# Depthwise convolution computed on VectorE instead of as four matmuls per half

## The edit

The convolution's matmuls become one projection per half (two matmuls in place of eight). ScalarE copies the projection to SBUF, with the last 96 columns also as the next tile's halo. VectorE multiplies and adds the four taps, for half 0 after the product of expert 1 and for half 1 after that of expert 2. ScalarE's silu of the result moves behind expert 3. The gate matmuls wait for the copy, and the width matmuls for the silu. The expansion of the older diagonal rows, `diagonals(k, 1)`, and the normalisation `norms_of(k + 2, p)` move from behind the product of expert 1 to the top of the turn, ahead of `weighted(k, p, 0)`. The routing steps are spread otherwise: 24 instead of 30 of 36 steps before the turn's last expert.

```diff
         pt = sb("pt", [P, 4, MQ])
         rstd = sb("rstd", [P, 2, MQ])
         xnT = sb("xnT", [P, 2, MT])
-        xrT = sb("xrT", [P, 2, HALO + MT])
+        xrT = sb("xrT", [P, MT])
+        xb = sb("xb", [P, 2, 2, HALO + MT])
+        acc = sb("acc", [P, 2, MT])
         th = sb("th", [P, MQ, E_ALL])
         r = {n: sb("r_" + n, [P, MQ, E_ALL]) for n in
              ("sig", "sc", "msk", "gt", "eq", "cum", "sel", "tw", "c", "r1")}
...
         g_out = sb("g_out", [P, MT])
 
         w_in = sb("w_in", [P, 2 * DI])
-        taps = sb("taps", [P, 4, DI])
-        conv_w = sb("conv_w", [P, 4, DI])
+        taps = sb("taps", [P, 2, 4])
         dtbc_w = sb("dtbc_w", [P, 2, DI + 2 * NS])
         b_dt = sb("b_dt", [P, DI])
         mask = sb("mask", [P, B])
...
             def conv(k, p, s):
                 pe.wait_ge(xrT_ok.sem, xrT_ok.at(k))
                 for c in range(2):
-                    for t in range(4):
-                        mm = pe.matmul(gu[:, s, c], conv_w[:, t, c * P:(c + 1) * P],
-                                       xrT[:, p, t * B:t * B + MT], start=(t == 0), stop=(t == 3))
+                    mm = pe.matmul(gu[:, s, c], w_in[:, c * P:(c + 1) * P], xrT[:], start=True, stop=True)
                 mm.then_inc(cv_ps.sem, 1)
 
             def gate_rows(k, p, s):
-                pe.wait_ge(xc_ok.sem, xc_ok.at(k))
+                pe.wait_ge(xb_ok.sem, xb_ok.at(k))
                 for q in range(MQ):
                     mm = pe.matmul(gu[:, s, q // 2, q % 2 * DI:(q % 2 + 1) * DI],
-                                   xrT[:, p, HALO + q * P:HALO + (q + 1) * P], w_in[:, DI:2 * DI],
+                                   xrT[:, q * P:(q + 1) * P], w_in[:, DI:2 * DI],
                                    start=True, stop=True)
                 mm.then_inc(gt_ps.sem, 1)
 
             def widths(k, i, s):
                 if i == 0:
+                    pe.wait_ge(xc_ok.sem, xc_ok.at(k))
                     pe.wait_ge(G_ok.sem, G_ok.at(k))
                 else:
                     pe.wait_ge(fq_ok.sem, fq_ok.at(k, 1))
...
                     spread(k, p, 0)
                 if has_routing(kk):
                     if kk == -1:
-                        pe.wait_ge(inner_w, 2)
+                        pe.wait_ge(inner_w, 1)
                     else:
                         pe.wait_ge(hb_ok.sem, hb_ok.at(k, 1))
                     conv(k1, p1, 1 - p)
...
         def _(act):
             g_ok.give(act)
             cT_ok.give(act)
-            act.wait_ge(inner_w, 2)
+            act.wait_ge(inner_w, 1)
 
             def main(k, p, j, b):
                 s = (p + j) % 2
...
                     main(k, p, 1, p)
                 if has_routing(kk):
                     act.wait_ge(cv_ps.sem, cv_ps.at(k1))
-                    act.wait_ge(xc_st.sem, xc_st.at(k1, 0))
-                    act.activation(xc[:, 0], gu[:, 1 - p, 0], ACT.Silu, bias=cols[:, 0:1])
-                    act.activation(xc[:, 1], gu[:, 1 - p, 1], ACT.Silu, bias=cols[:, 1:2]).then_inc(xc_ok.sem, 1)
+                    act.wait_ge(tapped.sem, tapped.at(k, 8))
+                    act.activation(xb[:, 1 - p, :, HALO:], gu[:, 1 - p], ACT.Copy)
+                    act.activation(xb[:, p, :, 0:HALO], gu[:, 1 - p, :, MT - HALO:], ACT.Copy).then_inc(xb_ok.sem, 1)
                 if has_experts(kk):
                     main(k, p, 2, p)
                 if has_routing(kk):
...
                                    ACT.Silu).then_inc(G_ok.sem, 1)
                 if has_experts(kk):
                     main(k, p, 3, p)
+                if has_routing(kk):
+                    act.wait_ge(tapped.sem, tapped.at(k1, 8))
+                    act.wait_ge(xc_st.sem, xc_st.at(k1, 0))
+                    act.activation(xc[:, 0], acc[:, 0], ACT.Silu, bias=cols[:, 0:1])
+                    act.activation(xc[:, 1], acc[:, 1], ACT.Silu, bias=cols[:, 1:2]).then_inc(xc_ok.sem, 1)
+                if has_experts(kk):
                     main(k, p, 4, p)
                 if has_routing(kk):
                     act.wait_ge(z_ok.sem, z_ok.at(k1, 2))
...
                     act.activation(g_out[:], py[:], ACT.Silu).then_inc(g_ok.sem, 1)
                 if has_norms(kk):
                     act.wait_ge(tp_r.sem, tp_r.at(k + 2))
-                    act.activation(xrT[:, p, HALO:], pf[:, 1], ACT.Copy)
-                    act.activation(xrT[:, 1 - p, 0:HALO], pf[:, 1, MT - HALO:MT], ACT.Copy).then_inc(xrT_ok.sem, 1)
+                    act.activation(xrT[:], pf[:, 1], ACT.Copy).then_inc(xrT_ok.sem, 1)
 
             turns(act, body)
             rows(MCH - 1, 0)
...
                 v.tensor_scalar(w_in[:], w_in[:], cols[:, 2:3], None, ALU.mult).then_inc(vset, 1)
                 v.wait_ge(vset, 1)
                 v.sem_inc(inner_w, 1)
-                v.tensor_tensor(conv_w[:], taps[:], w_in[:, 0:DI].unsqueeze(1).broadcast_to([P, 4, DI]),
-                                ALU.mult).then_inc(inner_w, 1)
+
+            def convolve(k, p, c):
+                if c == 0:
+                    v.wait_ge(xb_ok.sem, xb_ok.at(k))
+                    v.wait_ge(xc_ok.sem, xc_ok.at(k - 1))
+                v.tensor_scalar(acc[:, c], xb[:, p, c, 0:MT], taps[:, c, 0:1], None, ALU.mult).then_inc(tapped.sem, 1)
+                for t in range(1, 4):
+                    v.wait_ge(tapped.sem, tapped.at(k, 4 * c + t))
+                    v.scalar_tensor_tensor(acc[:, c], xb[:, p, c, t * B:t * B + MT], taps[:, c, t:t + 1], acc[:, c],
+                                           ALU.mult, ALU.add).then_inc(tapped.sem, 1)
 
             def multiplied(k, p, j, b):
 
...
                 if kk == -1:
                     inner_weights()
                 if has_experts(kk):
+                    diagonals(k, 1)
+                if has_norms(kk):
+                    norms_of(k + 2, p)
+                if has_experts(kk):
                     weighted(k, p, 0)
                 for j in range(1, NJ):
                     if has_experts(kk):
                         multiplied(k, p, j, 1 - p if j == 6 else p)
-                        if j == 1:
-                            diagonals(k, 1)
-                    if has_norms(kk) and j == 1:
-                        norms_of(k + 2, p)
                     if has_routing(kk):
+                        if j < 3:
+                            convolve(k1, 1 - p, j - 1)
                         if j == 3:
                             width_rows(k1, 0, 1 - p)
                         if j == 4:
...
                             clamped(k1)
                             drive_rows(k1, 1 - p)
                     if has_experts(kk):
-                        route((0, 9, 7, 5, 5, 1, 3, 0, 0)[j])
+                        route((0, 2, 3, 6, 6, 2, 4, 1, 0)[j])
                         weighted(k, p, j)
                 route(DCH + 1)
                 if has_routing(kk):
...
     w = lambda n: i["L0_attn_" + n]
     halves = lambda a: c(a.reshape(2, P, -1).transpose(1, 0, 2))
     out["w_in"] = c(w("W_in").T)
-    out["taps"] = c(np.broadcast_to(w("conv_w")[:, 0].T.reshape(1, -1), (P, 4 * DI)))
+    out["taps"] = halves(w("conv_w")[:, 0])
     out["a_log"] = c(np.repeat(w("A_log").T.reshape(4, 4 * DI), B, 0))
     out["out_w"] = halves(w("W_out").T)
     w_b = w("W_B").reshape(4, 4, DI).transpose(1, 0, 2).reshape(NS, DI)
```

More of the change, by code:

```diff
@@ L183, in expert_phase @@
         cv_ps = cnt("cv_ps", 1)
+        xb_ok = cnt("xb_ok", 1)
+        tapped = cnt("tapped", 8)
         xc_ok = cnt("xc_ok", 1)
@@ L237, in _ @@
                 sp.dma_start(dst[:], io[src]).then_inc(front_load, 16)
-            for dst, src in ((w_in[:], "w_in"), (taps[:].rearrange("p t c -> p (t c)"), "taps"),
+            for dst, src in ((w_in[:], "w_in"), (taps[:], "taps"),
                              (cols[:, 0:2], "conv_b"), (cols[:, 2:3], "norm_w"), (dtbc_w[:], "dtbc_w"),
@@ L288, in _ @@
             pool.memset(mhalf[:], -0.5).then_inc(consts, 1)
-            pool.memset(xrT[:, 0, 0:HALO], 0.0).then_inc(consts, 1)
+            pool.memset(xb[:, 0, :, 0:HALO], 0.0).then_inc(consts, 1)
             pool.wait_ge(consts, 6)
```

## The computation

```python
xn = x * jax.lax.rsqrt(var + 1e-06) * norm_w
proj = xn @ W_in.T
x_branch, gate = (proj[..., :D_INNER], proj[..., D_INNER:])
xc = conv_general_dilated(swapaxes(x_branch, 1, 2), conv_w, (1,), [(D_CONV - 1, 0)], feature_group_count=D_INNER)
xc = xc + conv_b[None, :, None]
xc = xc * jax.nn.sigmoid(xc)            # silu
dt = soft_clamp(jax.nn.softplus(xc @ W_dt.T + b_dt), 0.001, 0.1, 0.5)
Bp = xc @ W_B.T; Cp = xc @ W_C.T        # then the state scan
g = silu(moe(layernorm(x)))             # 16 routed experts and 2 shared, beside it
```

## The kernel as it stood

| | before |
|---|---|
| time, median of 3 | 2015.1 us |
| profiled execution, its time | 2014.17 us |
| its span | 2012.4 us |
| TensorE busy | 1685.2 us (84%) |
| VectorE busy | 1428.4 us (71%) |
| ScalarE busy | 1093.4 us (54%) |
| GpSimd busy | 774.7 us (38%) |
| turn of one tile in the expert phase | 44 us (two turns in the stretch from 330 to 418 us) |
| TensorE, VectorE, ScalarE busy in that stretch of 88 us | 82.77, 58.75, 35.09 us |
| granted TensorE clock in that stretch | 0.99 |

### Profiler output for the unedited kernel

The page is one execution under the profiler, slowest core; times in us unless marked ns, Lnnn a source line. Parts: engine busy times, 40 slices in busy tenths (PEclk is TensorE's granted clock), DMA queues, the critical chain, the costliest instruction groups (busy, mean ns, idle before and its releaser), DMA issues. The chain is left out here.

```text
span 2012.4 us, 33078 instructions
## 1 busy us (share of the span) xinstructions
PE 1685.2 (84%) x10712; PEld 997.6 (50%) x10712; DVE 1428.4 (71%) x2937; ACT 1093.4 (54%) x1773; POOL 774.7 (38%) x500
## 2 busy tenths in 40 slices
PE   4789999999899995888888988888889847777776
PEld 2444444544444442555555555555555536566552
DVE  2666676667666662878887688887877837877867
ACT  2333433334333333867777677876777725555533
POOL 1000100000000002868777677886867633343300
PEclk9899999999999997867777677886776868998988
DMA  4223233322332225545554355554454341221002
GB/s 133 94 97 128 101 118 117 109 99 99 120 120 105 94 89 126 142 119 132 131 132 131 102 135 146 136 137 127 127 136 113 83 123 43 63 61 44 22 1 84
DMA packets 257299, 212.11 MB, mean 105 GB/s; under 512 B 21440, under 2 KB 243648, under 8 KB 257184
## 3 DMA queue, kind: packets, MB, share of 16 engines
q1 hardware_dynamic: 257184, 210.69, 36.2%
HBM read 126.72 MB, written 83.89 MB: 105 GB/s over the span
## 5 line engine op out<-in xcount | busy, mean ns | idle before, releaser
L942 POOL TENSOR_TENSOR s_z<-s_a,s_dtb 128x1024 f32<-128x1024 f32 x256 | 595.8, 2364 | 8.9 <-DMA s_dtb<-dt 8.9
L967 PE MATMUL s_U<-s_dtx,s_bd 32*128 32x256 f32 x2048 | 363.7, 483 | 116.3 <-DVE s_h L1129 48.1
L1114 DVE TENSOR_TENSOR s_a<-s_h,s_dA 128x512 f32<-128x512 f32 x512 | 326.8, 678 | 41.6 <-ACT s_dA L1054 41.6
L967 PEld LDWEIGHTS s_U<-s_dtx,s_bd 32*128 32x128 f32 x2048 | 218.4, 227 | 243.0 <-issue 89.5
L1054 ACT ACTIVATE s_dA<-s_z 128x512 f32<-128x512 f32 x512 | 287.3, 593 | 90.3 <-DVE s_a L1114 84.0
L1129 DVE TENSOR_TENSOR s_h<-s_a,s_U 128x512 f32<-128x512 f32 x460 | 293.4, 678 | 2.5 <-PE s_U L967 2.3
L1046 ACT ACTIVATE s_z<-s_z 128x1024 f32<-128x1024 f32 x256 | 267.2, 1044 | 5.7 <-POOL s_z L942 5.7
L307 POOL TENSOR_SCALAR m_pt<-m_mv 128x4 f32<-128x4 f32 x16 | 3.7, 231 | 597.5 <-DVE m_mv L638 597.5
L513 ACT ACTIVATE m_sl<-m_gu 128x512 f32<-128x512 f32 x144 | 85.4, 593 | 202.2 <-PE m_gu L327 202.0
L326 PE MATMUL m_gu<-m_xnT,m_gate_w 128*128 128x512 f32 x288 | 155.8, 623 | 46.5 <-DVE m_hb L616 40.1
L1011 PE MATMUL s_Y<-s_h,s_cd 128*32 128x256 f32 x2048 | 183.7, 521 | 1.9 <-DVE s_h L1129 1.9
(11 more groups left out here) (188 smaller groups left out, 2546.7 us busy)
## 6 DMA issues: line engine op xcount, KB each, us to landing
bcd<-m_bcd SPq DMA_DIRECT2D x32, 1024.0 KB, 4.0
s_dtb<-dt SPq DMA_DIRECT2D x256, 128.0 KB, 2.9
s_dtx<-dtx SPq DMA_DIRECT2D x128, 128.0 KB, 3.0
s_bd<-bcd SPq DMA_DIRECT2D x128, 128.0 KB, 3.1
s_cd<-bcd SPq DMA_DIRECT2D x256, 64.0 KB, 2.8
xc<-m_xc SPq DMA_DIRECT2D x16, 512.0 KB, 2.7
G<-m_G SPq DMA_DIRECT2D x16, 512.0 KB, 2.9
dt<-m_dt SPq DMA_DIRECT2D x16, 512.0 KB, 3.0
```

What stands on the lines that cost most here:

```text
L942: pool.tensor_tensor(z[:, t % ZR].rearrange("p (n d) -> p n d", n=4), a16[:], dtb[:, j % RING, t % 4].unsqueeze(1).broadcast_to([P, 4, DI] ...
L967: mm = pe.matmul(U[:, t % 2, n // 2, n % 2 * DI:(n % 2 + 1) * DI], bd[r, s, q, n % 2 * P:(n % 2 + 1) * P], dtx[r, s, q], start=True, stop= ...
L1114: v.tensor_tensor(a[:, at], h[:, (t - 1) % HR, at], dA[:, at], ALU.mult).then_inc(v_ok.sem, 1)
```

## A guess before measuring

TensorE sets the pace; about 0.7 us saved per turn gives 10 us over 14 turns, first and last turns may add 4, less 3 for the clock leaves 11 us: 2004 us, range 1986 to 2020.

## Timing with the edit

The kernel now needs 2.3% more time.

The changed kernel takes 2056.9 us (median of 4 runs, 2039.9 to 2067.8); the kernel before, on the same chip, 2013.6 us. The ratio is 1.0233, with a 95% interval of 1.018 to 1.0286: 2.3% slower, where 0.5% faster was forecast. One execution of each kernel is profiled, and for the changed kernel it is the slowest of the four; times inside the kernel, such as the end of its first phase, come from that one execution.

The account below looks back on a forecast made before the run.

Parts of the forecast that it names:

- TensorE's work falls by 5.3 us a turn and most of it does not reach the end, because the convolution covered VectorE and GpSimd.: Convolution matmuls on TensorE: 7.03 us falls to 1.76 us, over 80 us in 16 tiles, mostly not gained at the end.
- From the last moments to the end of GpSimd's chain pass 3.9 us, and they stay.: At the turn's top: GpSimd's chain keeps its 3.9 us, and the diagonal rows' 2.29 us on VectorE fit into that gap.
- The terms of the sum are instruction times and waits.: Path to expert 2: GpSimd's chain to 341.9, normalisation to 344.0, weighting and product to 345.4, routing steps to 345.9.
- A half's taps take 2.4 us.: VectorE's taps before the widths: 0.35 + 3 x 0.63, with the gaps 2.4 us a half, from half of 1218 and 689 ns.
- 3 us in all for the clock.: Taken off the whole kernel's gain: 3 us for a clock that may fall after TensorE's new gaps.
- Expert 2 starts 12.6 us after the next tile's expert 0, the widths 21.2 us after it: In the turn: expert 2 starts at 345.9, about 2 us earlier; ScalarE's silu ends near 354.5, against 355.19 before.
- six more routing steps at 0.2 us: Small routing steps at the turn's end, 0.2 us each, add about half a microsecond, from 345.4 to 345.9.
- The strongest way to slower: the clock falls behind the new gap, 2024 us.: TensorE's 3 us idle lowers the clock; half-speed matmuls cost 1.5 us a turn, 23 us on 2001; slower had chance 0.16.

## Looking back

### Why the prediction was wrong

The change takes three quarters of the convolution's matmuls from TensorE and gives VectorE eight tap operations. The forecast was 2004 us, 0.7 us less in each turn; measured were 2056.9 us, with turns of 49.4 instead of 45.5 us. The main cause is two costs that the forecast did not have: VectorE's expansion of the diagonals, moved beside GpSimd's chain, holds up GpSimd's first operation until it ends (2.07 us in place of 0.23), and VectorE's lengthened loop is fetched again at each pass (four pauses of 2.9 us). Each lengthens the idle stretch in which TensorE has no convolution to run any more, and behind that stretch its clock falls. With both taken away (the diagonal expansion at the turn's top cut to 1 of 32 columns, which leaves that part of the scan's input out, and VectorE's loop written out) the kernel takes 1997.7 us, ratio to before 0.9957 (0.9924 to 0.9991), and its first phase ends 55.2 us earlier than in the changed kernel, which had lost 47.0.

- *TensorE's work falls by 5.3 us a turn and most of it does not reach the end, because the convolution covered VectorE and GpSimd.* Right (the matmuls hold it 1.88 us instead of 7.03, 5.2 us less). With all the moves but the eight matmuls kept, the ratio was 1.0005 (0.9974 to 1.0036) and the first phase ended 8.6 us later than before instead of 47.0, although GpSimd's first operation took 2.07 us there too.
- *From the last moments to the end of GpSimd's chain pass 3.9 us, and they stay.* This step failed first. The 2.29 us of the diagonals do fit the gap by their length, but they do not run beside GpSimd for nothing: its first operation took 2.07 us instead of 0.23 and ended with VectorE's instruction, and the chain took 5.8 us. With the diagonals cut small that operation was at 0.23 us again and the kernel took 2034.4 instead of 2056.9 us; the first phase ended 24.3 us earlier, which is 1.8 us times 13 or 14 turns. The Trainium skill, "SBUF — State Buffer", "Who interferes with whom", states that a VectorE instruction with two SBUF inputs contends with a GpSimd instruction that reads SBUF, and that the loser waits for the whole instruction; both inputs of the expansion lie in SBUF, and the trace agrees: GpSimd's operation ended 0.09 us after VectorE's.
- *The terms of the sum are instruction times and waits.* A term was missing, the fetch of instructions. VectorE's loop over two turns has 16 more operations; after the change VectorE stood 2.9 us at each of four loop starts, waiting for nothing that the profile shows, and 20 packets of instructions were fetched between 242 and 634 us where there had been 1. With VectorE's program written out the kernel took 2038.7 us, the pauses were gone although 8 packets were still fetched in that stretch, and the first phase ended 21.1 us earlier. The Trainium skill, "Runtime: NRT & Kernel Launch", "Instruction fetch mechanics", states that a taken branch whose target is outside the small instruction memory makes the engine wait for a DMA fetch; the trace agrees, with 20 fetches, five for each of the four pauses.
- *A half's taps take 2.4 us.* Mis-sized: 2.8 us (0.48 and three times 0.75, with the gaps), 0.8 us more in a turn. The forecast halved the times of instructions of double width, 689 and 1218 ns, and put down 0.35 and 0.63 (the halves are 0.34 and 0.61). This was not the loss: with the two costs away the taps are all still there and the kernel is 0.4% faster than before.
- *3 us in all for the clock.* Too little. TensorE's gap was forecast at 3 us and measured at 5.0, or 8.5 at a loop start, and behind it the clock fell to 0.50, for 3.4 us in an ordinary turn (416.6 to 420.0 us); none of 13 turns kept a mean of 1.00, where 8 had before the change. VectorE then waited 0.9 us for the matmuls. The projection run three times over, as a filler in the gap, kept the clock up and made an ordinary turn 46.7 instead of 47.7 us, but the total rose to 2066.9 us, since the same filler lengthened the first turns by 9.5 us, and the turns with a pause kept a gap of 5.0 to 5.2 us and their fall of the clock. That puts the fall at about 1 us in a turn. With the small diagonals it cost more: 2.8 us in the turn looked at, where expert 2 to the widths took 11.3 us at the lowered clock and 8.4 at the full one.
- *Expert 2 starts 12.6 us after the next tile's expert 0, the widths 21.2 us after it* (345.9 and 354.5 us against 333.3, in the turn of the kernel before that it started from). In the ordinary turn of the changed kernel it is 15.0 and 25.1 us. With the two costs gone it is 12.8 and 21.3 us at full clock, 0.2 and 0.1 us off. That is in part luck: the taps between the two points are 0.8 us longer than forecast, so some other term there was as much too long, and of six more routing steps at 0.2 us, 1.2 us in all, the sum had counted about 0.5 without a reason. A turn at full clock then takes 44.2 us against 44.7 before, 0.5 us less where 0.7 was forecast.
- *The strongest way to slower: the clock falls behind the new gap, 2024 us.* The mechanism was there, at about 1 us in an ordinary turn of the changed kernel against the 1.5 us forecast. By itself it was not the main cause: with the two missing costs gone, 10 of 13 turns ran at full clock although TensorE still idled 2.85 us at that place.

Nor was the order alone at fault: with the diagonals and the normalisation in their old places and the taps kept, the kernel took 2053.0 us, ratio 1.028 (1.0222 to 1.0338), with a gap of 4.2 us before expert 3 in place of 5.0 before expert 2.

Two things stay open in part. The written-out loop saved 21 us where four pauses of 2.9 us make 12; the turns that begin with a pause also ran at a mean clock of 0.90 to 0.93 instead of 0.96, but what share of the other 9 us is the clock's was not measured. And both edits together exceed their sum by 10 us: with both, 10 of 13 turns ran at full clock; with the small diagonals alone 2, with the written-out loop alone none. That the 10 us are this clock fits, and no run changes the clock alone.

### What to carry to other kernels

Before an instruction is moved into a gap, look at what the other engines do in that gap: an engine that is "waited for" is part of the path, and what runs beside it can stretch it, as 2.3 us of VectorE stretched a 0.23 us operation to 2.07. Time taken from an engine, even one that is busy 94% of the time as TensorE here, is worth only what the next chain leaves: 0.5 us of 5.2 in a turn at full clock with both new costs gone. Lengthening the body of a loop has a price of its own: look at the instruction queues and at the first instruction behind the loop's start. Compare turns at the same granted clock first: a turn of the same work took 44.7 us at 1.00 and 46.4 at 0.96.

### What the runs showed of the hardware

- GpSimd's four-element operation on SBUF, started 0.28 us after VectorE's 2.26 us operation with two SBUF inputs, ended 0.09 us after it. In another place (the old order, a turn with a pause) the third operation of the chain was caught so, with 1.94 us in place of 0.20:

```profile
459.41 2.29 DVE L680 TENSOR_TENSOR m_bcd<-m_bc,m_mask 128x2048 f32<-128x2048 f32 x1
...
459.82 1.94 POOL L312 TENSOR_TENSOR m_pt<-m_rstd 128x4 f32<-128x4 f32 x1
```

- Sixteen more operations in a loop of two turns turned one packet of instructions in about 390 us into 20 packets of 8 KB, five for each of four loop starts, each with a pause of 2.9 us. Written out, the same program fetched 8 packets and had no such pause.
- After gaps of TensorE of 5.0 us and more before expert 2, no turn kept a mean granted clock of 1.00. After 2.85 us with both costs away it held in most. After 3.13 us with the small diagonals alone it held ahead of the first pause and fell in turns after one, so the gap alone does not decide. A gap of 2.43 us before expert 8 was followed by matmuls at full speed (1.12 us) in most turns and at half speed (2.05 us) in some, in the kernel with the old order; in the kernel before, the turn of 46.4 us shows it too (the second matmuls behind that gap took 1.70 us in place of 1.02, at 328.7 us).
- The same turn of the kernel before took 44.68 us at a granted clock of 1.00 and 46.1 to 46.4 us at 0.96.
